# Attention of 16 heads in the third decoder layer: two units weighed together, at another place of the step

## The diff under test

Units are weighed two at a time, product by product in turns on two neighbouring groups of 32 columns. A pair is given after the scores of steps 4, 6, 8 and 10 and ahead of that step's turn, where a unit was given after the turn of steps 3 to 10. Turned probabilities have four buffers instead of two, and ScalarE waits for a pair's weighing where it waited for a unit's.

```diff
@@ -2514,7 +2514,7 @@
     vblk = r.take(BATCH, 8, 2, 16)
     bk = r.take(2, KC)
     yT = k.work.take(KC, TOK)
-    pr, pT = k.work.take(2, 16, SEQ), k.work.take(2, NT, P)
+    pr, pT = k.work.take(2, 16, SEQ), k.work.take(2, 2, NT, P)
     mx, sm, rs = k.work.take(2, 16), k.work.take(2, 16), k.work.take(2, 16)
     blank = k.work.take(D)
     with k.stage("bk", "qk", "queries", "keys", "xb", "v", "vzero", "vals", "scored", "maxed", "centred", "expd", "summed", "recip", "probs", "turned", "copied", "pv",
@@ -2583,16 +2583,18 @@
                                                pr[:, u % 2, 2 * j:2 * j + 2, :].rearrange("p a t -> p (a t)"), k.ident)
                 last.then_inc(s["turned"], 1)
 
-            def weigh(u):
-                c, i = divmod(u, 4)
-                pe.wait_ge(s["copied"], 2 * u + 2)
+            def weigh(pair):
+                c = pair // 2
+                pe.wait_ge(s["copied"], 4 * pair + 4)
                 if c:
                     pe.wait_ge(s["yT"], 1)
                 for b in range(BATCH):
-                    last = nc.tensor.matmul(ps[32 * i:32 * i + 32, 4 + b // 8, (b % 8) * SEQ:(b % 8 + 1) * SEQ],
-                                            vblk[:, b, u, :, :].rearrange("p g d -> p (g d)"),
-                                            pT[:, u % 2, b // 2, 64 * (b % 2):64 * (b % 2) + 64], start=True, stop=True,
-                                            tile_position=(0, 32 * i))
+                    for e in range(2):
+                        u, at = 2 * pair + e, 32 * ((2 * pair + e) % 4)
+                        last = nc.tensor.matmul(ps[at:at + 32, 4 + b // 8, (b % 8) * SEQ:(b % 8 + 1) * SEQ],
+                                                vblk[:, b, u, :, :].rearrange("p g d -> p (g d)"),
+                                                pT[:, pair % 2, e, b // 2, 64 * (b % 2):64 * (b % 2) + 64], start=True, stop=True,
+                                                tile_position=(0, at))
                 last.then_inc(s["pv"], 1)
 
             def outputs(j, c):
@@ -2602,6 +2604,8 @@
             for u in range(8 + 3):
                 if u < 8:
                     scores(u)
+                if u >= 4 and u % 2 == 0:
+                    weigh((u - 4) // 2)
                 if u == 9:
                     pe.wait_ge(s["yT"], 1)
                     pe.wait_ge(s["centred"], 7)
@@ -2609,9 +2613,6 @@
                         outputs(j, 0)
                 if 2 <= u < 10:
                     turn(u - 2)
-                if u >= 3:
-                    weigh(u - 3)
-            pe.wait_ge(s["copied"], 16)
             for j in range(4, NT):
                 outputs(j, 0)
             pe.wait_ge(s["yT"], KC)
@@ -2633,13 +2634,13 @@
 
         def copy_turned(act, u):
             act.wait_ge(s["turned"], u + 1)
-            if u >= 2:
-                act.wait_ge(s["pv"], u - 1)
+            if u >= 4:
+                act.wait_ge(s["pv"], u // 2 - 1)
             for n in range(2):
-                nc.scalar.copy(pT[:, u % 2, 4 * n:4 * n + 4, :].rearrange("p a b -> p (a b)"), ps[:, 2 + n, :]).then_inc(s["copied"], 1)
+                nc.scalar.copy(pT[:, (u // 2) % 2, u % 2, 4 * n:4 * n + 4, :].rearrange("p a b -> p (a b)"), ps[:, 2 + n, :]).then_inc(s["copied"], 1)
 
         def copy_out(act, c):
-            act.wait_ge(s["pv"], 4 * c + 4)
+            act.wait_ge(s["pv"], 2 * c + 2)
             nc.scalar.activation(yT[:, c, :], ps[:, 4:6, :].rearrange("p a b -> p (a b)"), ACT.Identity,
                                  bias=w.bias[:, 2, c:c + 1]).then_inc(s["yT"], 1)
```

## The computation

```python
def _L2_attn_ref(x, Wq, bq, Wk, bk, Wv, bv, Wo, bo):
    q = einsum('btc,hcd->bhtd', x, Wq) + bq
    k = einsum('btc,hcd->bhtd', x, Wk) + bk
    v = einsum('btc,hcd->bhtd', x, Wv) + bv
    scores = einsum('bhtd,bhsd->bhts', q, k) * D ** -0.5
    probs = softmax(scores + causal)
    y = einsum('bhts,bhsd->bhtd', probs, v)
    return y.transpose(0, 2, 1, 3).reshape(Bn, Tn, H * D) @ Wo + bo

x = x + _L2_attn_ref(_layernorm(x), ...)
```

## Baseline

| | before |
|---|---|
| time, median of 3 runs | 1304.01 us (1302.72 to 1310.49) |
| the profiled execution: its time, its span | 1311.67 us, 1309.9 us |
| TensorE busy | 1224.3 us (93% of the span) |
| VectorE busy | 780.8 us (60%) |
| ScalarE busy | 556.4 us (42%) |
| mean granted TensorE clock | 0.988 |

### Profiler output for the unedited kernel

The page is one execution under the profiler, slowest core; times in us unless marked ns, Lnnn a source line. Parts: engine busy times, 40 slices in busy tenths (PEclk is TensorE's granted clock), DMA queues, the critical chain, the costliest instruction groups (busy, mean ns, idle before and its releaser), DMA issues. The chain is left out here.

```text
span 1309.9 us, 30828 instructions
## 1 busy us (share of the span) xinstructions
PE 1224.3 (93%) x13048; PEld 890.8 (68%) x13048; DVE 780.8 (60%) x1463; ACT 556.4 (42%) x982; POOL 375.6 (29%) x323
## 2 busy tenths in 40 slices
PE   6999998989999999999999999999998978998988
PEld 3469996557996668788876766676774445776545
DVE  4755455775347483633356856899647566864762
ACT  3631333676545463533343342232423454542651
POOL 0144322106651000455530003655103224522100
PEclk9979999999999999999999999999998999999999
DMA  4000001209006000100019044000035412201000
GB/s 128 4 2 4 4 4 50 82 7 219 21 1 217 3 3 2 37 1 1 1 50 287 3 126 145 1 2 2 3 122 185 130 41 57 56 20 33 2 1 33
DMA packets 81048, 68.39 MB, mean 52 GB/s; under 512 B 24968, under 2 KB 76880, under 8 KB 80784
## 3 DMA queue, kind: packets, MB, share of 16 engines
q1 hardware_dynamic: 78096, 63.63, 17.3%
q0 software_dynamic: 768, 2.10, 0.5%
q10 hardware_dynamic: 2048, 0.70, 0.2%
HBM read 53.82 MB, written 8.39 MB: 47 GB/s over the span
## 5 line engine op out<-in xcount | busy, mean ns | idle before, releaser
L1715 PE MATMUL ps<-fixed 128*128 128x512 bf16 x367 | 93.0, 396 | 1.8 <-PEq L78 1.8
L1982 PE MATMUL ps<-rounded 128*128 128x512 f32 x384 | 91.2, 393 | 2.0 <-POOL rounded L2015 1.0
L1982 PEld LDWEIGHTS ps<-rounded 128*128 128x128 f32 x384 | 70.9, 188 | 20.3 <-POOL rounded L2015 5.4
L2015 POOL TENSOR_TENSOR rounded<-weights,rounded 128x256 fp32r<-128x256 f32 x32 | 23.7, 760 | 171.3 <-ACT rounded L2033 171.3
L1276 PE MATMUL ps<-rounded 128*128 128x512 f32 x288 | 70.8, 399 | 0.4 <-DVE rounded L1330 0.3
L1715 PEld LDWEIGHTS ps<-fixed 128*128 128x128 bf16 x367 | 35.7, 100 | 39.7 <-issue 8.3
L1276 PEld LDWEIGHTS ps<-rounded 128*128 128x128 f32 x288 | 53.1, 188 | 13.5 <-issue 2.0
L1367 POOL TENSOR_TENSOR fixed<-fixed,cross 128x1024 f32<-128x1024 f32 x16 | 38.0, 2373 | 80.0 <-DVE cross L1308 79.9
L2122 DVE TENSOR_TENSOR work<-work,ps 128x512 f32<-128x512 f32 x32 | 22.0, 687 | 62.1 <-ACT work L2050 60.0
L1656 POOL TENSOR_TENSOR work<-weights,work 64x512 f32<-64x512 f32 x32 | 41.2, 1286 | 55.4 <-DMA work<-work 21.7
L1903 DVE SCALAR_TENSOR_TENSOR fixed<-ps,work,fixed 128x256 f32<-128x256 f32 x64 | 27.7, 479 | 46.7 <-PE ps L1806 46.6
(11 more groups left out here) (506 smaller groups left out, 2983.7 us busy)
## 6 DMA issues: line engine op xcount, KB each, us to landing
weights<-in_L_ffn_masksT SPq DMA_DIRECT2D x32, 256.0 KB, 5.8
weights<-in_L_ffn_fc_w SPq DMA_DIRECT2D x16, 256.0 KB
weights<-in_L_xattn_Wq SPq DMA_DIRECT2D x2, 2048.0 KB, 9.8
weights<-in_L_xattn_WoT SPq DMA_DIRECT2D x2, 2048.0 KB, 11.4
work<-work SPq DMA_DIRECT2D x64, 64.0 KB, 2.0
sorted_in<-work SPq DMA_DIRECT2D x1, 3072.0 KB, 15.8
work<-sorted_in SPq DMA_DIRECT2D x12, 256.0 KB, 3.0
sorted_out<-work SPq DMA_DIRECT2D x12, 256.0 KB, 2.2
```

The lines of the kernel that those rows point to most:

```text
L1715: k.nc.tensor.matmul(k.ps[:, bank, :], k.ident16, k.causal, start=True, stop=True)
L1982: last = nc.tensor.matmul(ps[:, 2 * (n % 2) + i, :], a[:, q % 2, i, c, :], b[:, c, half * BANK:(half + 1) * BANK], start=c == 0 and part = ...
```

## A guess before measuring

TensorE was taken to pace the loop narrowly, 5.36 us a step against VectorE's 5.16. Some 3 us of waits at the first two pairs, 0.2 back per odd step and nothing at the end were netted to +1.5: 1305.5 us, range 1301.5 to 1309.

## On the chip

Change in run time: +0.38%.

With the change the kernel takes 1311.02 us (median of 20 runs, 1308.23 to 1315.82); before, in 20 runs beside them, 1305.24 us. The ratio is 1.0038, 95% interval 1.0026 to 1.0050: about 5 us slower by the ratio, 5.8 between the medians.

What follows compares the result with a forecast made beforehand.

Steps and rivals of the forecast that it cites:

- its sign: Whole kernel: a small loss, net about +1.5 us; chances 0.95 within 1%, 0.04 slower and 0.01 faster by over 1%.
- the wait at the full clock: First two pairs: the turn stands behind a pair needing ScalarE's copy; some 3 us there, net about +1.5 us.
- an unlikely rival: Loop: TensorE's new gaps lower its clock, two or three 5.36 us steps double, near 1318 us; slower by over 1%: 0.04.
- The chain of waits: First two pairs: subtraction waits for the turn, turn for the pair, pair for ScalarE's copy; 1.6 us longer per even step.
- the 7.0 forecast: Even step, one subtraction to the next: subtraction, exponential, two copies, pair, turn and handing over, 7.0 us against 5.36.
- odd steps give back 0.2 each: Odd steps of the loop: each shortens by 0.2 us, the most that VectorE's pace lets through.
- 3 us for two even steps: First two pairs: each even step 1.6 us longer, some 3 us in all, a little less at the first.
- The pair: Weighing of two units: 64 alternating passes at 0.036 us, 2.3 us instead of about 3.8.
- a rival of the forecast: Pairs run at half of 0.036 us a pass, VectorE's pace wins, near 1303 us; no separate chance given.
- The end: After the last turn: copy and pair, 1.05 + 2.3 us, against about 3.6 for two weighings before; no change.

## Afterwards

### Why the prediction was right in its sign by another cause, and wrong in its size

The forecast was a small loss of 1.5 us, 1305.5 us, from a wait at the full clock. The measured loss is about 5 us (ratio 1.0038, 1.0026 to 1.0050), and 1311.02 us lies above the range of 1301.5 to 1309. That the sign came out is luck: at the full clock the change cost nothing that the runs can tell from zero (0.9994, 0.9972 to 1.0017), and the loss came from a fall of the clock, which the forecast's sum did not hold. Of the 5.5 us between forecast and measurement, 1.2 are the base: the median of three runs was 1304.01, that of twenty 1305.24.

**The main cause is TensorE's clock.** The change takes work off TensorE in a loop in which VectorE alone needs 5.15 us a step, and weighs units in pairs that wait for ScalarE's copy, so TensorE waits 1.1 to 1.7 us in each step and 3.4 us near the end. Its granted clock, 1.00 throughout this loop in the trace of before, fell to between 0.73 and 0.79 in four of five stretches, and pairs of 1.98 us took 3.0 to 3.6, a turn of 1.09 us up to 1.97. With 46 unused products put into these gaps (called filling below), order and pairs as in the change, the clock was 1.00, the kernel took 1305.37 us against 1305.62 before (ratio 0.9994, 0.9972 to 1.0017), and the loop was 36.94 us long: 0.43 above before, against 6.14 above without them. By these traces 5.7 of the loop's 6.1 us are the clock; the two ratios, 1.0038 and 0.9994 of some 1305 us, are 5.7 us apart as well.

**The step that failed** is the sum of the wait at the full clock, "net about +1.5 us". It carried the durations of a busy TensorE into steps in which TensorE would no longer be busy, and so put the cost of a lower clock at nothing. The fall of the clock was named, but as an unlikely rival that doubles two or three steps and ends near 1318 us; it came in all three profiled kernels that weigh in pairs without filling, and cost 5.7 us in this loop of the change. The rows read ahead could have told: TensorE set the pace of the loop only by 0.2 us, so nearly all of the 6 us to be saved had to come back as idle time of TensorE.

**The chain of waits was right.** The subtraction waits for the turn, the turn for the pair, the pair for ScalarE's copy, at the first two pairs. At the full clock an even step takes 6.45 us instead of the 7.0 forecast, 1.1 more than before rather than 1.6, and odd steps give back 0.2 each, as forecast. The forecast's own terms (3 us for two even steps, 0.2 back in each of two odd ones, 3.35 against 3.6 us at the end) add up to some 2.3 us rather than 1.5, still within its range; by the traces at the full clock the loop grew by 0.4.

**The pair was put too dear.** 64 passes were reckoned at 0.036 us each, 2.3 us, from another part of the kernel that alternates between two groups of 64 columns; on two groups of 32 columns they took 1.98 us at the full clock, 0.031 each, which is not the half of 0.036 either that a rival of the forecast gave them.

**The end was put at nothing and gives back 1.2 us at the full clock**: 13.74 us from the last subtraction to the output products, against 14.90 before. With the fallen clock it took 15.42.

**The place was not the point.** With the pairs after the turn, so that no turn waits for a pair that waits for a copy, the kernel took 1310.06 us (1.0034); with TensorE kept busy as well, 1303.97 (0.9981, 0.9964 to 0.9997). The alternation itself is a gain: at the change's place but unit after unit, two units took 3.57 us at the full clock against 1.98, and the kernel 1319.27 us.

**What stays open** is which of the gaps makes the clock fall, and whether less work alone is enough. The kernel before had waits of 1.09 and 2.33 us in this loop and kept 1.00. The same kernel with half of its weighing left out had its clock fall (0.73 to 0.88 in three stretches) and took 1304.29 us, no clear difference from before (0.9988, 0.9974 to 1.0002); but the first of its falls came ahead of any work left out. With the pairs after the turn, without and with filling, the profiled runs show falls at 701 and 712 us, also ahead of the first product that the change moves. So some falls are not the change's doing, and the loss is read from the medians and not from one trace.

### What to carry to other kernels

Where TensorE and another engine are nearly level, as in this loop, work taken off TensorE comes back as idle time, and behind idle time what is left can run at half rate, as the pairs did here (3.47 us against 1.98). So reckon the step at the lower clock too, and look at the granted clock of the stretch, not only at busy times. A gain of this kind may need filling to be kept: the pairs lost 4 to 5 us without it, and with it, given after the turn, brought some 2 us (ratio 0.9981, 0.9964 to 0.9997).

### What the runs showed of the hardware that was not expected

- Idle stretches of TensorE of little more than 1 us, in a loop that keeps it busy otherwise, stand ahead of a granted clock of 0.50: with the change, waits of 1.09 and 1.11 us ahead of a first fall of some 3.4 us. The longest stretch at 0.50, from about 737 to 747 us, takes in the end of a wait of 1.7 us and one of 3.4.
- The length of a wait doesn't settle it. The kernel before waited 2.33 us once in this loop, the change 1.74 us ahead of the turn at 724.73, and the clock stayed at 1.00 in both stretches. With the pairs after the turn the clock fell at 701 us with TensorE busy 4.70 of the 5 us before.
- 64 float32 passes of 64 columns took 1.98 us alternating between two groups of 32 columns and 3.57 on one group after the other, at the full clock: about 0.03 against 0.056 us each.
- The clock moves the time of a whole run: the profiled run of before, with a fall elsewhere (0.74 from 65 to 98 us), took 1311.67 us where the median is 1305.24, and so came out slower than the profiled run of the change, 1309.47.
